# Audio tower on one core: the softmax maxima of a batch's last four heads are taken at the start of that batch's own step

**Profile.** How to read it: one execution, slowest core, us unless ns; L and a number is a source line. 1 busy time by engine, 2 the same in 40 slices (tenths; PEclk the granted TensorE clock), 3 DMA queues, 4 the chain that set the end, 5 groups by cost and what they waited for, 6 DMA issues and landing times.

```text
span 710.7 us, 14796 instructions
## 1 busy us (share of the span) xinstructions
PE 590.7 (83%) x4416; PEld 441.9 (62%) x4416; DVE 483.1 (68%) x1712; ACT 335.0 (47%) x837; POOL 414.1 (58%) x643
## 2 busy tenths in 40 slices
PE   5957999998999989889889779998999999999000
PEld 4633655755656656557545458787889999998000
DVE  3456775786776867867867555476766777777495
ACT  1301454463463453543646255457566777776000
POOL 5330354534875956848938365546677666666474
PEclk9867999999999999999999999999999999999555
DMA  5263505717348156265189423335596555552795
GB/s 167 71 145 78 132 13 134 194 46 165 93 106 179 58 123 155 63 144 131 54 173 336 140 92 87 113 93 180 178 299 180 168 162 147 171 169 67 271 412 197
DMA packets 65503, 104.54 MB, mean 147 GB/s; under 512 B 13544, under 2 KB 52407, under 8 KB 65041
## 3 DMA queue, kind: packets, MB, share of 16 engines
q1 hardware_dynamic: 48673, 73.96, 39.0%
q0 software_dynamic: 11840, 24.98, 10.2%
q10 hardware_dynamic: 4912, 4.65, 2.0%
HBM read 60.21 MB, written 44.95 MB: 148 GB/s over the span
## 4 chain that ended last, share of the span: by engine, by line
PE 42%; POOL 14%; DVE 13%; issue 5%; ACT 3%; DMA 1%; ACTq 0%; SPq 0%; POOLq 0%; DVEq 0%
PE ex L838 13%; PE pv L846 7%; PE work L818 4%; POOL expert_rows L1520 4%; PE pv L615 4%; POOL total L1618 3%; PE mx L838 3%; PE work L651 2%; POOL P L1531 2%; DVE nmax L1176 2%; POOL rstd L1553 1%; DVE nmax L1179 1%; POOL hcur L1540 1%; PE work L631 1%; POOL resid L1548 1%
## 5 line engine op out<-in xcount | busy, mean ns | idle before, releaser
L1604 POOL DMA_INDIRECT results<-scaled,place_i x108 | 105.4, 976 | 59.9 <-issue 41.7
L1520 POOL DMA_INDIRECT expert_rows<-n,row_i x96 | 101.8, 1060 | 20.5 <-issue 18.7
L838 PE MATMUL ex<-rowsT,w_now 128*128 128x128 f32 x816 | 108.7, 276 | 3.0 <-ACT rowsT L1021 1.2
L838 PEld LDWEIGHTS ex<-rowsT,w_now 128*128 128x128 f32 x816 | 99.2, 192 | 5.8 <-issue 4.1
L1531 POOL TENSOR_SCALAR_AFFINE_SELECT P<-P 128x256 f32<-128x256 f32 x128 | 52.8, 412 | 63.0 <-ACT P L899 61.7
L1176 DVE TENSOR_REDUCE nmax<-mx 128x1 f32<-128x371 f32 x128 | 68.8, 538 | 21.2 <-PE mx L585 20.4
L846 PE MATMUL pv<-w,hidden 128*128 (+1 forms) x264 | 79.8, 384 | 2.4 <-DVE scaled L1417 1.5
L1021 ACT ACTIVATE rowsT<-work 128x256 f32<-128x256 f32 x132 | 50.6, 384 | 48.0 <-PE work L818 47.5
L897 ACT ACTIVATE P<-ex 128x371 f32<-128x371 f32 x128 | 60.8, 475 | 26.1 <-PE ex L600 24.5
L1038 ACT ACTIVATE w_now<-w 128x512 f32 x108 | 67.4, 624 | 7.2 <-PE ex L838 5.3
L1384 DVE TENSOR_TENSOR hidden<-silu,ex 128x128 f32<-128x128 f32 x108 | 31.1, 288 | 44.7 <-ACT silu L1050 44.6
(11 more groups left out here) (210 smaller groups left out, 1330.4 us busy)
## 6 DMA issues: line engine op xcount, KB each, us to landing
rows<-expert_rows SPq DMA_DIRECT2D x108, 134.5 KB, 2.2
yc<-results SPq DMA_DIRECT2D x24, 512.0 KB, 10.9
qk_scratch<-qkp SPq DMA_DIRECT2D x16, 576.0 KB, 3.9
Qs<-qk_scratch SPq DMA_DIRECT2D x96, 96.0 KB, 3.2
w<-w_in SPq DMA_DIRECT2D x3, 2176.0 KB
Ks<-qk_scratch SPq DMA_DIRECT2D x16, 288.0 KB, 5.0
Ks<-qk_scratch SPq DMA_DIRECT2D x16, 192.0 KB, 5.4
expert_rows<-n SPq DMA_DIRECT2D x24, 128.0 KB, 4.4
```

Of the source, the lines that this page charges most:

```text
L838: mm = pe.matmul(hid_place(j)[:, units], w, rowsT[:, j % 2, 128 * c:128 * (c + 1)], start=(c == 0), stop=(c == KC - 1))
L1520: nc.gpsimd.indirect_dma_start(out=expert_rows, out_offset=bass.IndirectOffsetOnAxis(ap=row_i[0:ROWS[t], n:n + 1], axis=0), in_=n2[0:ROWS[ ...
L1604: nc.gpsimd.indirect_dma_start(out=results, out_offset=bass.IndirectOffsetOnAxis(ap=place_i[:, u:u + 1], axis=0), in_=scaled[:, u, :], in_ ...
```

**Timings so far.**

- time, median of 3 runs: 715.1 us (714.01 to 715.34)
- the profiled execution: its time, its span: 712.47 us, 710.7 us
- TensorE matmul (PE) busy: 590.7 us, 83%
- VectorE (DVE) busy: 483.1 us, 68%
- GpSimd (POOL) busy: 414.1 us, 58%
- ScalarE (ACT) busy: 335.0 us, 47%
- chain that ended last: PE, POOL, DVE: 42%, 14%, 13%

**Computes.**

```python
h = _L0_tok_ref(x, ...)                       # 5-tap convolution, relu, batch norm
h = h + _L0_attn_ref(_layernorm(h), ...)      # 16 heads
h = h + _L0_ffn_ref(_layernorm(h), ...)       # 16 experts, 4 for a token, and a shared one
# attention:
scores = jnp.einsum('bhki,bhqi->bhkq', k, q) / math.sqrt(HS)
scores = jnp.where(mask, scores, jnp.float32(NEG_INF))
prob = jax.nn.softmax(scores, axis=2)
combined = jnp.einsum('bhkq,bhkl->bhql', prob, v)
```

**Patch.** In steps 0 to 6, the first four heads take the maxima of heads 12 to 15 of the step's own batch; heads 4 to 15 then take heads 0 to 11 of the next batch. Step -1 no longer takes its last four heads in its tail; step 6 takes the last four of batch 7 in its tail. The second half's split, transpose and transfer move from heads 0 and 1 to head 4, the first half's from heads 8 and 10 to heads 12 and 14, where its transfer stands behind the first half of the stack loads. The order of the banks follows, with a list of its own for step 7.

```diff
-WORK = ([("tb", 0, "T"), ("mt", 1, "E"), ("tb", 1, "T"), ("conv", 0, "F"), ("rt", 0, "R"), ("conv", 1, "F"), ("rt", 1, "R"), ("tb", 2, "T"),
-         ("conv", 2, "F"), ("onorm", 0, "E"), ("lg", 0, "R")] + [("n1t", t, "F") for t in range(NT)]
-        + [("onorm", 1, "E"), ("qk", 0, "F"), ("mt", 0, "M"), ("qk", 1, "F"), ("rk", 0, "R"), ("onorm", 2, "E"), ("qk", 2, "F"), ("qk", 3, "F"),
+WORK = ([("conv", 0, "F"), ("rt", 0, "R"), ("conv", 1, "F"), ("rt", 1, "R"), ("conv", 2, "F"), ("mt", 1, "E"), ("onorm", 0, "E"), ("lg", 0, "R")]
+        + [("n1t", t, "F") for t in range(NT)]
+        + [("onorm", 1, "E"), ("qk", 0, "F"), ("qk", 1, "F"), ("rk", 0, "R"), ("onorm", 2, "E"), ("qk", 2, "F"), ("mt", 0, "M"), ("qk", 3, "F"),
            ("onorm", 3, "E"), ("v", 0, "F"), ("ot", 0, "E"), ("ot", 1, "E")] + [("out", t, "E") for t in range(NT)] + [("v", 1, "F"), ("v", 2, "F")])
+LAST_WORK = ([("tb", 0, "T"), ("mt", 1, "E"), ("tb", 1, "T"), ("rt", 0, "R"), ("rt", 1, "R"), ("tb", 2, "T"), ("onorm", 0, "E"), ("lg", 0, "R"),
+              ("onorm", 1, "E"), ("rk", 0, "R"), ("onorm", 2, "E"), ("onorm", 3, "E"), ("ot", 0, "E"), ("ot", 1, "E")]
+             + [("out", t, "E") for t in range(NT)])
...
# SyncE
-                if X and M:
-                    send_maxima(m, 0)
...
-                    if M and not X and half == 0:
+                    if M and half == 0:
                         send_maxima(m, 0)
...
# TensorE
                     if X:
                         exp_scores(h)
-                        if M:
-                            maxima_scores(m, h)
-                    elif M and h >= FIRST_MAXIMA:
+                        if M and h < FIRST_MAXIMA:
+                            maxima_scores(s, h - FIRST_MAXIMA + H)
+                    if M and h >= FIRST_MAXIMA:
                         maxima_scores(m, h - FIRST_MAXIMA)
-                    if X and h == 1:
+                    if beside and h == 1:
                         transpose_maxima(s, 1)
...
-                    if X and M and h == 10:
-                        transpose_maxima(m, 0)
...
+                    if X and M and h == FIRST_MAXIMA:
+                        transpose_maxima(s, 1)
...
-                    if M and not X and h == 14:
+                    if M and h == 14:
                         transpose_maxima(m, 0)
...
-                if M and not X:
+                if M and s == B - 2:
                     maxima_scores(m, H - FIRST_MAXIMA)
...
-                if M and not X:
+                if M and s == B - 2:
                     maxima_scores(m, H - FIRST_MAXIMA + 1)
...
+                if M and s == B - 2:
+                    maxima_scores(m, H - FIRST_MAXIMA + 2)
                 if X:
...
+                if M and s == B - 2:
+                    maxima_scores(m, H - FIRST_MAXIMA + 3)
                 if F:
                     project_v(1)
-                    if M and not X:
-                        maxima_scores(m, H - FIRST_MAXIMA + 2)
                     project_v(2)
-                    if M and not X:
-                        maxima_scores(m, H - FIRST_MAXIMA + 3)
...
# VectorE (ScalarE's copies of the maxima move in the same way)
-                    if X and h == 0:
+                    if X and h == (FIRST_MAXIMA if M else 0):
                         split_maxima(s, 1)
...
-                    if M and h == (HH if X else HH + FIRST_MAXIMA):
+                    if M and h == HH + FIRST_MAXIMA:
                         split_maxima(m, 0)
-                    if X and M:
-                        maxima(m, h)
-                    elif M and h >= FIRST_MAXIMA:
+                    if X and M and h < FIRST_MAXIMA:
+                        maxima(s, h - FIRST_MAXIMA + H)
+                    if M and h >= FIRST_MAXIMA:
                         maxima(m, h - FIRST_MAXIMA)
...
-                if M and not X:
-                    for h in range(H - FIRST_MAXIMA, H):
-                        maxima(m, h)
+                if M and s == B - 2:
+                    maxima(m, H - FIRST_MAXIMA)
...
                 if X:
                     normalise(3)
+                if M and s == B - 2:
+                    maxima(m, H - FIRST_MAXIMA + 1)
+                    maxima(m, H - FIRST_MAXIMA + 2)
...
+                if M and s == B - 2:
+                    maxima(m, H - FIRST_MAXIMA + 3)
                 if X:
                     for t in range(NT):
                         ln2_norm(t)
```

More of the change, by code:

```diff
@@ L102, in work_plan @@
     for s in range(-2, B):
-        units = FIRST_WORK if s < 0 else WORK
+        units = FIRST_WORK if s < 0 else WORK if s < B - 1 else LAST_WORK
         n = sum(stages(s)[stage] for _, _, stage in units) % 2
@@ L981, in step @@
                         copy_raw(h // 4 - 1)
+                    if X and M and h == FIRST_MAXIMA:
+                        copy_maxima(s, 1)
                     if f + 1 < B and h == 7:
@@ L985, in step @@
                         first_part(2)
-                    if M and h == (10 if X else 14):
+                    if M and h == 14:
                         copy_maxima(m, 0)
```

**After the run.** New time over old: 1.0183, so slower.

The kernel after takes 728.83 us (median of 4 runs, 723.86 to 730.02) where the kernel before takes 715.0 us (median of 4, 714.01 to 715.34): slower, ratio 1.0183 with a 95% interval of 1.0147 to 1.0219. The profiled execution spans 726.5 us.

The account below looks back on a forecast made before the run. TensorE carries the steps, held by VectorE at each step's start. Gains of 2 to 3 us (step -1), about 3.5 us (steps 1 to 5) and 1 us (projection), less 2.5 us, net about 4.5 us: 710.6 us, range 705.5 to 716.0.

Parts of the forecast that it names:

- Head 12 is less free for the split: First half's split moved to head 12: less hidden than at head 4, taking back the rest of 2.8 us beyond 1 us.
- Steps 1 to 5 gain 0.7 us each at the second head: Second head's mask matmul no longer waits behind VectorE's split: 0.7 us each in steps 1 to 5, about 3.5 us.
- Head 4 hides the other split: Split moved from head 0 to head 4: the following convolution and value product on TensorE should hide it.
- Step -1 gives 2 to 3 us: Tail of step -1: four maxima leave, saving 2 to 3 us of 5.4 us before the first exponent head.
- The second query-key projection loses its wait: New bank order frees this projection of its wait, 2.8 us over six steps; 1 us counted as gain.
- The tail of step 6 costs 2.5 us: Tail of step 6: added maxima delay the value product about 1 us and reductions precede the normalisation; 2.5 us lost.
- The strongest way to the other side: Late second-half maxima cost 1 us at head 8 in six steps, head 12's split as much: 717.5 us; slower given 0.18.

**Why the prediction was wrong.**

The prediction was 710.6 us and faster; the change makes the kernel slower, 728.83 us against 715.0.

**The main cause.** The split of the first half's maxima, four short VectorE operations, was moved from head 8 to head 12, where GpSimd computes two subtractions of 0.83 to 0.90 us each for the query and key parts, with masks between them. VectorE's operations are held there: the split takes 2.2 to 3.4 us in steps 0 to 5 in place of 0.8 to 1.1 us. The reductions behind it come late, and TensorE waits 1.1 to 2.35 us at head 13 of each of these steps, 10.0 us in all. In steps 3, 4 and 5 its granted clock then averages 0.76, 0.76 and 0.64 over heads 13 and 14 where it was 1.00, which adds to the loss but isn't needed for it: the same wait of 2.35 us cost 3.0 us in step 2, at the full clock, and 5.6 us in step 5. Between heads 13 and 15, six steps lose 19.6 us. With the two subtractions cut to 8 columns and the split left in its place, the split took 0.83 us, the loss fell to 3.3 us and the time to 711.53 us. With the split moved behind head 13's work and the subtractions whole, the time was 714.87 us. The kernel before with only the split (and its transpose and transfer) moved took 724.48 us. Beside these three the kernel before took 714.34 us.

The Trainium skill, "SBUF — State Buffer", section "Who interferes with whom", says that a VectorE instruction with two inputs in SBUF contends with a GpSimd instruction that reads SBUF, and likewise a cast in a two-port mode, where whoever issues second is blocked for the whole of the other's instruction. The trace agrees in the main. The split's last subtraction, which reads two such inputs, took 1.19 us in step 4 beside GpSimd's subtraction of 0.90 us and the two masks behind it, and 0.21 us when GpSimd's subtractions were cut short. The first cast took 0.86 us beside GpSimd's subtraction in step 0, and 0.16 us there when that was cut short:

```profile
105.06 0.86 DVE L1223 CAST nm_parts<-nmax 128x24 bf16<-128x24 f32 x1
...
104.99 0.90 POOL L1565 TENSOR_TENSOR qkp<-r,qkp 128x371 bf16<-128x371 f32 x1 [1.09 <-ACT qkp L923]
```

The second cast was never held: it took 0.18 us in each step, in step 4 (from 306.39 us) wholly inside GpSimd's subtraction (306.26 to 307.16).

**Point by point.**

- *Head 12 is less free for the split; about 1.8 us in all are given back (2.8 less the 1 that was counted).* This is the step that failed. It counted the split at head 12 at less than 2 us and left out what GpSimd does at that moment. The loss was 19.6 us over six steps, of which 16.3 went with the two subtractions.
- *Steps 1 to 5 gain 0.7 us each at the second head, one of 17 such waits (13.8 us).* Right in its mechanism and too small: from head 0 to head 2 each step is 1.2 us shorter, as the split and its transpose have gone from there. But only seven of the 17 waits stand at a second head, 5.0 us of the 13.8.
- *Head 4 hides the other split behind a convolution and a value product.* Not wholly. With only the first half's split, transpose and transfer moved away, heads 2 to 13 became 5.1 us shorter over six steps, and with the whole change 1.4 us. The difference of 3.7 us is an estimate of what the split at head 4 and the shift of the maxima cost there.
- *Step -1 gives 2 to 3 us.* It gave about 1.0 us. From the issue of the maxima's transfer to the first exponent head it is 5.69 us where it was 6.65 us. That head started at 76.93 us (77.03 before), as the execution had come to that issue 0.86 us later; and it waited 1.07 us for the transfer, which stands in the queue behind nine stack loads. The first two heads, rid of the split, gained 1.7 us.
- *The second query-key projection loses its wait.* Right: 2.8 us fell to 0.3 us.
- *The tail of step 6 costs 2.5 us.* About right: 2.1 us from head 15 to head 2 of step 7 (11.7 us behind the kernel before at the one, 13.8 us at the other).
- *The strongest way to the other side: the second half's maxima come too late for head 8, and head 12's split costs as much.* The first part of this did not happen; there is one wait of TensorE for such a transfer, the 1.1 us at the start of step 0. The second part named the right place, but priced it at 1 us a step where it was 3.3 us. Nor does its 717.5 us add up: twice 1 us in each of six steps, on top of 710.6 us, is 722.6 us.

**What stays open.** Step 6 loses 3.0 us between heads 2 and 13. There TensorE comes to its value product earlier and waits 1.58 us for GpSimd's masks, where it waited 0.62 us before; heads 4 and 5 then run at a granted clock of 0.77 and 0.84. With the split moved behind head 13, or with the subtractions cut short, that wait is the same, the clock there is 1.00, and the stretch loses 1.4 and 1.0 us. From the start of step 7 to the end the kernel after loses another 3 us. Neither was tried by itself. Nor was it tried which of GpSimd's operations holds which operation of the split: the shortened subtractions take away their own time and the gaplessness of GpSimd's work at once. In step 4 the split's first subtraction (0.83 us, 305.52 to 306.35) overlaps GpSimd's by 0.09 us only and lies mostly beside the issue of an indirect transfer (305.06 to 306.23). With GpSimd's subtractions cut short it took 0.18 us beside such an issue.

**What to carry to other kernels.**

A short VectorE operation on SBUF has no fixed price: before it is moved, read GpSimd's timeline at the new place as well as VectorE's, and price it by the same operation beside a busy GpSimd. A helper of 1 us that stands ahead of the reductions that feed TensorE is paid as TensorE's wait, and in some steps also as the lower clock after it. Here the place behind head 13's work, where GpSimd's subtractions are over, was worth about 13 us: 0.5 us above the kernel before in place of 13.8.

**What the runs showed of the hardware.**

- A 24-element subtraction of VectorE, 0.18 us alone, took 1.41 us at the most in the kernel after. In step 5 it lasted from 357.44 to 358.85 us, past GpSimd's subtraction (357.31 to 358.21) and both masks behind it (to 358.80), so that it was held over three instructions in a row. In step 0 the first cast, from 105.06 to 105.92 us, ended 0.03 us behind the one subtraction that it stood beside (104.99 to 105.89).
- GpSimd did not pay for it: its subtractions average 866 ns in the kernel after and 867 ns in the kernel before.
- With GpSimd's subtractions cut short, all four operations of the split ran in step 4 beside the issue of one indirect transfer on GpSimd (296.64 to 297.81 us), at 0.16 to 0.21 us each.
- In step 4 of the kernel after, a wait of TensorE of 1.42 us was followed by about 3 us of products at the lower clock (0.52 us each for one that takes 0.32), so the two heads of step 4 took 7.1 us in place of 3.5. The clock is no fixed part of the price: in the kernel before with only the split, its transpose and its transfer moved, the same wait of 1.42 us in step 4 was followed by products at 0.32 us, and the stretch from head 13 to head 15 lost 2.1 us there and not 3.6.
